# Graph layer and routed FFN: space clearing and the x load in smaller pieces over the first part; last aggregation with four sum banks, six row buffers and the router product on GpSimd

### What is the reference?

```python
x = x + gnn(layernorm(x))          # x: 12500 x 256
x = x + ffn(layernorm(x))

def gnn(x):                        # 212500 edges, sorted by dst
    h = x @ W
    msgs = h[edge_col] * edge_val[:, None]       # edge_col = dst
    agg = segment_sum(msgs, edge_row)            # edge_row = src
    return agg + bias

def ffn(x):
    weights = x @ wr + br                        # the router product, one number a row
    sel = rows with the 6249 largest weights
    y = (gelu(sel @ w1 + b1) @ w2 + b2) * weights[sel]
    return x with y added at the selected rows   # the others stay
```

### What does the change do?

In the first part, space is cleared from row 416 of a tile on instead of 384 (224 rows a tile instead of 256, on 112 partitions), ten tiles a step in nine steps and the rest in a tenth (before: fourteen tiles a step in seven steps); the second space gets eight tiles a step instead of seven. The bulk of x (tiles 16 to 97), before three loads on SyncE's queue ahead of the steps, is now four loads on ScalarE's queue behind the clears of steps 0, 1 and 9. In the last stage TensorE has four banks for sums and four `hot` buffers instead of two of each, there are six row buffers instead of four, VectorE makes `hot` two tiles ahead instead of one, GpSimd multiplies by the router's weights and VectorE only reduces, and statistics, shifts and dots stand elsewhere in VectorE's order. The tags compared with are read from PSUM.

```diff
--- before.py
+++ after.py
@@ -27,7 +27,7 @@
 MAIN = 5
 EXTRA = 28
 STRIDE = (MAIN + 1) * P
-FLOOR = 3 * P
+FLOOR = 416
 EARLY = 2
 LISTS = 32
 
@@ -218,7 +218,7 @@
                 kit.h_copied = sem("h_copied")
                 kit.bias_added = sem("bias0_added")
                 kit.h_stored = [sem(f"h_stored{i}") for i in range(2)]
-                kit.x_loaded = [sem(f"x_loaded{i}") for i in range(4)]
+                kit.x_loaded = [sem(f"x_loaded{i}") for i in range(6)]
                 kit.last_cleared = sem("last_tile_cleared")
                 kit.any_wide = sb(edge_ctx, "any_wide", [1, 1])
                 kit.flag = sb(edge_ctx, "flag", [1, 1], I32)
@@ -329,10 +329,11 @@
 
 def clear_space(engine, kit, which, h, n, first, count, cleared=None):
 
-    rows = count // P
+    rows = 2 if count > P else 1
+    parts = count // rows
     at = kit.space[which][bass.ds(h * STRIDE, n * STRIDE), :].rearrange("(b r) d -> b (r d)", r=STRIDE)
-    at = at[:, first * kit.ROWLEN:(first + count) * kit.ROWLEN].rearrange("b (p e) -> p b e", p=P)
-    engine.dma_start(at, kit.zero[:, 0:rows * kit.ROWLEN].unsqueeze(1).to_broadcast([P, n, rows * kit.ROWLEN])
+    at = at[:, first * kit.ROWLEN:(first + count) * kit.ROWLEN].rearrange("b (p e) -> p b e", p=parts)
+    engine.dma_start(at, kit.zero[0:parts, 0:rows * kit.ROWLEN].unsqueeze(1).to_broadcast([parts, n, rows * kit.ROWLEN])
                      ).then_inc(cleared or kit.space_cleared[which], 16)
 
 
@@ -401,7 +402,7 @@
                          ).then_inc(kit.x_loaded[0], 16)
             sp.wait_ge(consts_ready, CONSTS)
             clear_space(sp, kit, 0, NT - 1, 1, 0, 2 * P, kit.tail_cleared[0])
-            clear_space(sp, kit, 0, NT - 1, 1, 2 * P, P, kit.tail_cleared[0])
+            clear_space(sp, kit, 0, NT - 1, 1, 2 * P, FLOOR - 2 * P, kit.tail_cleared[0])
 
         @block.scalar
         def _(act):
@@ -582,12 +583,12 @@
                 body(k, 0, q0)
                 if k == 0:
                     body(0, 1, 1)
-                    with engine.Fori(2, 7) as q:
+                    with engine.Fori(2, 9) as q:
                         body(0, 2, q)
-                    for j in (7, 8):
+                    for j in (9, 10):
                         body(0, j, j)
-                    with engine.Fori(9, 23) as q:
-                        body(0, 9, q)
+                    with engine.Fori(11, 23) as q:
+                        body(0, 11, q)
                     for j in (23, 24):
                         body(0, j, j)
                 else:
@@ -692,10 +693,6 @@
             for i, (t0, t1) in enumerate(((2 * EARLY, 4 * EARLY), (4 * EARLY, 4 * EARLY + 8))):
                 sp.dma_start(base[:, t0:t1, :], kit.x[t0 * P:t1 * P, :].rearrange("(t p) d -> p t d", p=P)
                              ).then_inc(kit.x_loaded[1 + i], 16)
-            for t0, t1 in ((4 * EARLY + 8, NT - LISTS), (NT - LISTS, NT - 1)):
-                sp.dma_start(base[:, t0:t1, :], kit.x[t0 * P:t1 * P, :].rearrange("(t p) d -> p t d", p=P)
-                             ).then_inc(kit.x_loaded[3], 16)
-            sp.dma_start(base[0:kit.LAST, NT - 1, :], kit.x[N - kit.LAST:N, :]).then_inc(kit.x_loaded[3], 16)
             steps(sp, body)
 
         @block.vector
@@ -747,6 +744,8 @@
                         dve.wait_ge(kit.x_loaded[1], 16)
                     if j == 1 and bt == 0:
                         dve.wait_ge(kit.x_loaded[2], 16)
+                    if j == 9 and bt == 0:
+                        dve.wait_ge(kit.x_loaded[4], 16)
                     if node_lives(j, q, bt, 0):
                         node_sums(kit, dve, p, b)
                 else:
@@ -756,7 +755,9 @@
                     if j < 24 and node_lives(j, q, bt, 1):
                         add_bias(p - 1)
                     if j == 1 and bt == 3:
-                        dve.wait_ge(kit.x_loaded[3], 16 * 3)
+                        dve.wait_ge(kit.x_loaded[3], 16)
+                    if j == 10 and bt == 3:
+                        dve.wait_ge(kit.x_loaded[5], 32)
 
             def add_bias(p):
                 dve.wait_ge(kit.xn_made, p + 1)
@@ -932,24 +933,33 @@
             def body(k, j, q):
                 for bt in range(GROUPS_A_STEP):
                     if not (k == PARTS - 1 and j == 25 and bt == 3):
-                        part = k if j == 25 and bt == 2 else PARTS if k == 0 and j == 7 and bt == 2 else None
+                        part = k if j == 25 and bt == 2 else PARTS if k == 0 and j == 9 and bt == 2 else None
                         sum_copy(q if bt < 3 else q + 1, (bt + 1) % 4, part)
                     msg_copy(q, bt)
                     if bt % RUN_GROUPS == 0:
                         next_fields(q, bt // RUN_GROUPS)
                     if k == 0 and j < 24:
                         node_parts(j, q, bt)
-                if k == 0 and j < 7:
-                    clear_space(act, kit, 0, 14 * q, 14, FLOOR, 2 * P)
-                if k == 0 and j == 7:
+                if k == 0 and j < 9:
+                    clear_space(act, kit, 0, 10 * q, 10, FLOOR, MAIN * P - FLOOR)
+                if k == 0 and j == 9:
+                    clear_space(act, kit, 0, 90, NT - 90, FLOOR, MAIN * P - FLOOR)
                     clear_space(act, kit, 0, kit.extra0[0], EXTRA, MAIN * P, P)
-                if k == 0 and j == 9:
-                    clear_space(act, kit, 1, (q - 9) * 7, 7, FLOOR, 2 * P)
+                if k == 0 and j == 11:
+                    clear_space(act, kit, 1, (q - 11) * 8, 8, FLOOR, MAIN * P - FLOOR)
                 if k == 0 and j == 23:
+                    clear_space(act, kit, 1, 96, 2, FLOOR, MAIN * P - FLOOR)
                     clear_space(act, kit, 1, kit.extra0[1], EXTRA, MAIN * P, P)
+                if k == 0 and j in (0, 1, 9):
+                    n = {0: 0, 1: 1, 9: 2}[j]
+                    t0, t1 = ((16, 40), (40, NT - LISTS), (NT - LISTS, NT - 1))[n]
+                    act.dma_start(base[:, t0:t1, :], kit.x[t0 * P:t1 * P, :].rearrange("(t p) d -> p t d", p=P)
+                                  ).then_inc(kit.x_loaded[3 + n], 16)
+                    if n == 2:
+                        act.dma_start(base[0:kit.LAST, NT - 1, :], kit.x[N - kit.LAST:N, :]).then_inc(kit.x_loaded[5], 16)
                 if k == 0 and j == 24:
                     clear_space(act, kit, 1, NT - 1, 1, 0, 2 * P, kit.tail_cleared[1])
-                    clear_space(act, kit, 1, NT - 1, 1, 2 * P, P, kit.tail_cleared[1])
+                    clear_space(act, kit, 1, NT - 1, 1, 2 * P, FLOOR - 2 * P, kit.tail_cleared[1])
                 if k == 1 and j == 1:
                     clear_space(act, kit, 0, kit.extra0[2], EXTRA, MAIN * P, P)
                 if k == 1 and j == EXTRAS + 1:
@@ -978,10 +988,10 @@
             def body(k, j, q):
                 if j == 0 and k < 2:
                     pool.wait_ge(kit.tail_cleared[k], 32)
-                if k == 0 and j == 8:
-                    pool.wait_ge(kit.space_cleared[0], 16 * 8)
+                if k == 0 and j == 10:
+                    pool.wait_ge(kit.space_cleared[0], 16 * 11)
                 if j == 0 and k > 0:
-                    pool.wait_ge(kit.space_cleared[k % 2], 16 * {1: 15, 2: 9, 3: 16}[k])
+                    pool.wait_ge(kit.space_cleared[k % 2], 16 * {1: 14, 2: 12, 3: 15}[k])
                 if j == 0 and k >= 2:
                     pool.wait_ge(agg_done, ITEMS * (k - 1))
                 for bt in range(GROUPS_A_STEP):
@@ -1010,12 +1020,14 @@
     ident, lower = kit.ident, kit.lower
     ALL = GROUPS + 1
     STEP_CH = STEP_RUNS * CH
+    RING, HELD = 4, 6
     with ExitStack() as c:
         def ps(name, shape):
             return c.enter_context(nc.psum_tensor(name, shape, F32))
 
         rows = kit.rows
-        hot = sb(c, "last_hot", [P, 2, MAIN, P])
+        more_rows = sb(c, "more_rows", [P, 2, MAIN * ROWLEN])
+        hot = sb(c, "last_hot", [P, RING, MAIN, P])
         xn = sb(c, "xn1", [P, 2, TG, D])
         stats = sb(c, "stats1", [P, TG, 6])
         mv = sb(c, "mv1", [P, 2, TG, 2])
@@ -1023,7 +1035,8 @@
         shift = sb(c, "shift1", [P, 2, TG])
         junk = sb(c, "junk", [P, TG, D])
         wcur = sb(c, "wcur", [P, TG])
-        agg_ps = [ps(f"last_agg_ps{i}", [P, 2, D]) for i in range(2)]
+        agg_ps = [ps(f"last_agg_ps{i}", [P, 2, D]) for i in range(RING)]
+        tag_known = ps("last_tag_ps", [P, P])
 
         cur = sb(c, "any_cur", [P, STEP_RUNS, NFIELD, CH])
         key = sb(c, "any_key", [P, STEP_RUNS, CH])
@@ -1039,7 +1052,9 @@
         key_ps = ps("any_key_ps", [P, P])
         msg_ps = ps("any_msg_ps", [P, 2 * D])
 
-        rows_loaded = [sem(f"last_rows_loaded{i}") for i in range(4)]
+        rows_loaded = [sem(f"last_rows_loaded{i}") for i in range(HELD)]
+        tag_ready = sem("last_tag_ready")
+        multiplied = sem("last_multiplied")
         hot_ready = sem("last_hot_ready")
         agg_done = sem("last_agg_done")
         added = sem("last_added")
```

(78 more changed lines are left out.)

### What does the profiler show before the change?

The page is one execution under the profiler, slowest core; times in us unless marked ns, Lnnn a source line. Parts: engine busy times, 40 slices in busy tenths (PEclk is TensorE's granted clock), DMA queues, the critical chain, the costliest instruction groups (busy, mean ns, idle before and its releaser), DMA issues. The chain is left out here.

```text
span 3051.1 us, 51225 instructions
## 1 busy us (share of the span) xinstructions
PE 2561.8 (84%) x12659; PEld 2073.8 (68%) x12659; DVE 1886.9 (62%) x4298; ACT 1102.2 (36%) x3300; POOL 1844.2 (60%) x1823
## 2 busy tenths in 40 slices
PE   4466688878999899899999989999975787529997
PEld 3355566656888688688877778887764666428997
DVE  3355566655777566577766667676654666676664
ACT  2344455543444344344443434343330111112221
POOL 2355677776777677777777777777770111153443
PEclk8778899988999999999999999999998889759999
DMA  5888687889899997799888788898866777641222
GB/s 165 268 264 271 201 261 249 262 234 292 275 290 282 272 281 257 248 290 285 285 277 266 239 263 281 285 281 276 270 219 203 242 240 248 206 143 32 46 41 38
DMA packets 316440, 711.55 MB, mean 233 GB/s; under 512 B 45163, under 2 KB 158716, under 8 KB 316042
## 3 DMA queue, kind: packets, MB, share of 16 engines
q1 hardware_dynamic: 170170, 395.36, 44.6%
q0 software_dynamic: 89264, 231.89, 22.3%
q10 hardware_dynamic: 56917, 83.27, 8.5%
HBM read 378.97 MB, written 331.38 MB: 233 GB/s over the span
## 5 line engine op out<-in xcount | busy, mean ns | idle before, releaser
L995 POOL DMA_INDIRECT space<-msg,put_row x1664 | 1615.9, 971 | 669.8 <-issue 420.7
L866 PE MATMUL msg_ps<-window,pick 128*128 128x256 f32 x3328 | 828.5, 392 | 0.0
L928 ACT ACTIVATE msg<-msg_ps,cur 128x256 f32<-128x256 f32 x1664 | 675.0, 473 | 107.7 <-PE msg_ps L866 102.6
L876 PE MATMUL agg_ps<-held_rows,hot 128*128 128x256 f32 x2940 | 693.0, 382 | 23.8 <-DVE base L738 23.8
L866 PEld LDWEIGHTS msg_ps<-window,pick 128*128 128x128 f32 x3328 | 611.5, 194 | 68.2
L876 PEld LDWEIGHTS agg_ps<-held_rows,hot 128*128 128x128 f32 x2940 | 561.0, 191 | 109.5 <-DVE base L738 24.3
L716 DVE TENSOR_TENSOR pick<-rel,known_ps 128x1024 f32<-128x1024 bf16 x208 | 253.3, 1218 | 324.9 <-DMA rel<-rel_rows 322.1
L1135 PE MATMUL last_agg_ps<-held_rows,last_hot 128*128 128x256 f32 x1036 | 266.9, 421 | 101.6 <-DVE last_hot L1317 101.6
L1135 PEld LDWEIGHTS last_agg_ps<-held_rows,last_hot 128*128 128x128 f32 x1036 | 216.1, 212 | 152.4 <-DVE last_hot L1317 116.9
L909 ACT ACTIVATE before_sum<-rank_ps 128x98 fp32r<-128x98 f32 x416 | 104.2, 251 | 542.1 <-PE rank_ps L852 535.3
L848 PE MATMUL rank_ps<-before_sum,first_row_r 128*128 128x490 f32 x416 | 239.5, 576 | 65.1 <-DVE home L710 63.9
(11 more groups left out here) (195 smaller groups left out, 2327.8 us busy)
## 6 DMA issues: line engine op xcount, KB each, us to landing
held_rows<-space SPq DMA_DIRECT2D x392, 642.5 KB, 5.1
rel<-rel_rows SPq DMA_DIRECT2D x208, 256.0 KB
space<-zero ACTq DMA_DIRECT2D x11, 3598.0 KB, 20.0
window<-h_rows SPq DMA_DIRECT2D x208, 128.0 KB
space<-msg,put_row POOLq DMA_INDIRECT x1664
space<-zero ACTq DMA_DIRECT2D x14, 1799.0 KB
out<-base SPq DMA_DIRECT2D x1, 12416.0 KB
xn_rows<-xn ACTq DMA_DIRECT2D x24, 512.0 KB, 2.9
```

Of the source, the lines that this page charges most:

```text
L866: last = t_.matmul(msg_ps[half][:, i, :], lhsT=pick[:, g, e0:e0 + P], rhs=window[:, g, :], start=True, stop=True)
L876: last = t_.matmul(agg_ps[ring % 2][:, 0, :], lhsT=hot[:, ring % 2, m, :], rhs=data[:, m, 0:D], start=(m == 0), stop=(m == MAIN - 1))
L928: last = act.activation(msg[:, bt, kk, 0:D], msg_ps[half][:, i, :], ACT.Copy, scale=cur[:, g, WGT, k0 + kk:k0 + kk + 1])
L995: pool.indirect_dma_start(out=space[k % 2], out_offset=bass.IndirectOffsetOnAxis(ap=put_row[:, bt, kk:kk + 1], axis=0), in_=msg[:, bt, kk, ...
```

### What were the times without the change?

| | |
|---|---|
| time, median of 3 (lowest to highest) | 3075.62 us (3061.46 to 3076.09) |
| the profiled execution's own time | 3052.89 us |
| its span | 3051.1 us |
| PE busy | 2561.8 us (84%) |
| DVE busy | 1886.9 us (62%) |
| ACT busy | 1102.2 us (36%) |
| POOL busy | 1844.2 us (60%) |
| mean granted TensorE clock | 0.923 |
| moved by DMA | 711.55 MB, mean 233 GB/s |

### What did the forecast say?

Bounds: in the last aggregation the order of work between VectorE and TensorE, then DMA; in the first part DMA. 64 us less (67 back, 3 for the tail) plus 24 us less made 88 less: 2986 us, range 2948 to 3034.

### Faster or slower?

Change in run time: -3.0%.

The changed kernel takes 2979.41 us (2973.62 to 2983.61) against 3073.89 us, a ratio of 0.9699 with a 95% interval of 0.9668 to 0.9731: about 94 us less.

The account below looks back on a forecast made before the run.

Parts of the forecast that it names:

- What bounds the last stage: Last aggregation: order of work between VectorE and TensorE; four banks and one-hots two tiles ahead remove a 2.72 us pause.
- The loss that the prediction named: Last stage: short DMA waits keep TensorE at half clock, 17 us a group, adding 90 us; kernel about 3140 us.
- The next bound: Last stage: DMA bounds next, at a share of 0.95; a group goes from 13.3 to 10.5 us, about 67 us back.
- VectorE fits: Last stage: VectorE, busy 8.35 us a group, loses four dots of 446 ns and gains a reduction of about 1.4 us.
- The tail: End of the last stage: GpSimd's product behind the last tiles costs 3 us.
- The first part: Clears and loads of x, DMA-bound: fewer bytes and steadier queues give 24 us less.
- The freed loads: First part: loads of the steps no longer queue behind 10 MB of x, about 12 us less.
- this wait: First part: new waits for x behind clears in one queue take some of the gain back; no size given.

### Why the total was right and both of its terms were not

The main cause of the measured 94 us: in the last aggregation TensorE no longer pauses while VectorE does the statistics of a group. The stage fell from 333.9 to 235.1 us; with two banks of sums and the one-hots made one tile ahead, and the rest of the change kept, it took 304.0 us, with a pause of 2.17 us a group and a slow tile behind every second one.

- **What bounds the last stage (right).** The prediction read a group of 13.32 us as a pause of 2.72 us, a first tile at half clock and three tiles of 2.16 us, and said that four banks would remove the first two. In the changed kernel TensorE is busy 49.97 of 50 us at a granted clock of 1.00, the full 2.4 GHz. Before, the mean was 0.90 with a pause in each group, and 0.57 in the 4 us behind a pause. The loss that the prediction named, short waits for DMA that keep TensorE at half clock, did not come: such waits were 0.2 us in 180.
- **The next bound (wrong, the step that mis-sized the term).** The prediction took DMA's rate as proportional to its share, 242 GB/s at 0.75, allowed 0.95 of it and got 10.5 us a group and 67 us for the stage. DMA moved 358 GB/s at a share of 1.00, and the group came to 8.93 us, the pace of TensorE at 2.2 us a tile. The term was 99 us, 98 against a second trace of the kernel before. 242 / 0.75 is 323 GB/s, a tenth less than was reached, because a packet's time was not fixed: between 2400 and 2450 us packets of 5140 bytes took 257 ns on average before and 227 ns after. Why they took less was not tested. The Trainium skill, DMA: Bandwidth & Descriptors, section Where 436 GB/s comes from, gives about 358 GB/s as the HBM limit of one core. The measured 352 to 360 GB/s lies at that figure, but TensorE hardly waited for rows, so no run here shows whether it is a limit.
- **VectorE fits (right, barely).** The reduction took 1.21 us (estimated 1.4) and VectorE is busy 47.03 of 50 us. The product's move was needed: with it left on VectorE the stage took 261.9 us, and a dot took 672 ns on average instead of 446.
- **Row buffers (not spoken of).** The prediction gave the step from four to six buffers no term. With four the stage took 263.2 us.
- **The tail (right in size, as far as can be told).** 3 us were forecast; from the last add to the end it is 2.2 us more, 0.8 against the second trace, and two traces of the kernel before differ by 1.4.
- **The first part (wrong).** The prediction gave 24 us less, half for 3.2 MB fewer in the first space and half for loads freed from behind 10 MB of x. With the changes of the first part alone the kernel took 3068.98 against 3073.03 us, ratio 0.9992 (0.9977 to 1.0008), so at most 7 us less. The freed loads were worth more than the 12 us forecast: step 0, which had stood behind the loads of x, took 20.7 instead of 50.9 us. Two things ate it. The stall at the last clears of the first space grew from 43.8 us (step 7) to 58.7 us (step 9), with 5.5 MB of clears at once instead of 3.7 MB and the last load of x behind them, whose issue held ScalarE for 34 us. The prediction named this wait and gave it no size. With that load a step later step 9 took 51.3 us, and the kernel was 12 us faster, by intervals that just overlap. And clearing fewer rows did not make the clears faster: with 256 rows on 128 partitions instead of 224 on 112 the kernel was 21 us faster, while it moved 6.4 MB more. Fewer bytes were read as fewer microseconds; it was the form of the transfer that counted, and whether its partitions or its first row was not separated.

So the forecast of 88 us less against a measured 94 was luck in its sum: two errors nearly cancelled, 32 us too little in the last stage and some 20 too much in the first part. The terms as measured add up to a few us more than 94, within the interval of 83 to 102.

That the trace of before shows the edge steps ending 25 us sooner is no price of the change. That trace is of an execution of 3052.89 us, while the timed ones had a median of 3073.89, and a second profile of the same kernel ended its edge steps 19 us later than the first and 6 us before the changed kernel. A profile's own time should be held against the timed ones before a difference of some 20 us is read from it.

### What carries over to other kernels?

Where one engine in a chain has a block of other work in each group, size the ring (banks, one-hots and input buffers alike) so that the consumer lives through the block: here a pause of 2.7 us went with 4.4 us more a group (13.32 against 8.93), since TensorE's first tile after it ran slow. Put a large load on a queue only where its issuing engine can afford to stand: behind 5.5 MB of outstanding clears the two issues of a load took 34 us on ScalarE, while loads of 3 MB behind 2.3 MB were issued in 0.7 and 1.3 us. Where a step must wait for clears, look at which step holds that wait after the change, or a stall that only moved is counted as gain and loss. Before counting a smaller clear or copy as faster, look at its form: the smaller one here, on 112 partitions, was slower than the one on 128.

### What did the runs show of the hardware?

A tiny operation of VectorE took five times as long once GpSimd was busier. The shift of a group (128 x 4 elements, both inputs in SBUF), before and after, in the groups of the last stage (busy, mean ns):

```profile
L1244 DVE SCALAR_TENSOR_TENSOR shift<-mv,std 128x4 f32<-128x4 f32 (+1 forms) x25 | 4.1, 163 | 0.9
```

```profile
L1264 DVE SCALAR_TENSOR_TENSOR shift<-mv,std 128x4 f32<-128x4 f32 (+1 forms) x25 | 22.5, 899 | 0.8
```

In the timeline of after it runs from 2412.16 to 2413.06 us, and GpSimd's addition ends at 2413.04. From the third of the 25 shifts to the 23rd, each ends 17 to 24 ns behind such an addition; the one-hots, whose tags now come from PSUM, stay at about 0.80 us beside GpSimd's work. The Trainium skill, SBUF — State Buffer, section SBUF: two separate sides, states that VectorE with two SBUF inputs and a GpSimd operation that reads SBUF shut each other out for a whole instruction; this trace agrees, with 899 against 163 ns. With the product left on VectorE the dots agree too: the 24 of 98 that overlap an addition of GpSimd took 1362 ns on average and the other 74 took 415, while before only four overlapped one. No run here put the tags back into SBUF, so what that part of the change is worth stays open.

The issues of one load can take longer than a step: 34 us on ScalarE and 36 us on SyncE, while the two clears just ahead of it on ScalarE were issued in 1.03 us together. It was not a matter of the piece's own size: 18.46 of the 34 us are the issue of 84 KB. The Trainium skill, DMA: Bandwidth & Descriptors, section Issuing engines are not separate DMA queues, calls the issuing time usually small relative to the DMA; here, behind 5.5 MB outstanding, it was about as long as the two earlier loads of x took from issue to landing (32 to 34 us), and the measurement decides.

Packets of 2056 bytes took 109 ns on average in the 112-partition clears and 92 in the 128-partition ones.

The same pause need not cost the same clock. With two banks TensorE paused 2.17 us in each group, and the granted clock fell to half, for 3.4 us, behind 11 of the 22 pauses, every second one. With the pauses of 2.72 us of the kernel before it fell behind 18 of 22, and with those of 1.31 us, where the product was left on VectorE, behind none of 20.
